# A batch pipeline of six stages instead of five, with the queries ahead of the graph's messages and the logit rows behind the head scores

**Profile.** One profiled execution on the slowest core, in us unless ns is written; L12 is line 12 of the kernel. 1 busy time (PEld: TensorE's weight loads), 2 busy tenths in 40 slices (PEclk: granted clock), 3 DMA queues, 4 the chain that ended last, 5 costly groups with the idle time before them and its releaser, 6 DMA issues.

```text
span 986.7 us, 26722 instructions
## 1 busy us (share of the span) xinstructions
PE 940.2 (95%) x10006; PEld 656.0 (66%) x10006; DVE 800.3 (81%) x1930; ACT 588.0 (60%) x1771; POOL 509.1 (52%) x617
## 2 busy tenths in 40 slices
PE   8858899999999999999999999999999999999974
PEld 3526666767777667677776776777767767777652
DVE  6888888888888888888888888888888888888742
ACT  2335556667555566665555666655556666555563
POOL 1133456565655555546555555565555554656443
PEclk9989999999999999999999999999999999999997
DMA  8423566777777766666777656667766566685452
GB/s 301 139 62 87 140 132 147 127 151 154 153 168 160 147 144 127 142 153 150 169 160 147 144 124 144 154 150 169 160 147 144 122 146 154 151 169 129 96 99 43
DMA packets 307370, 140.68 MB, mean 143 GB/s; under 512 B 270848, under 2 KB 279040, under 8 KB 307328
## 3 DMA queue, kind: packets, MB, share of 16 engines
q1 hardware_dynamic: 297024, 113.84, 51.4%
q0 software_dynamic: 9728, 25.24, 11.0%
q10 hardware_dynamic: 576, 1.05, 0.3%
HBM read 32.80 MB, written 42.01 MB: 76 GB/s over the span
## 4 chain that ended last, share of the span: by engine, by line
PE 88%; DVE 7%; issue 2%; POOL 1%; DMA 1%; ACT 0%; POOLq 0%; DVEq 0%
PE bank L1082 81%; PE bank L1217 3%; PE bank L1185 2%; PE bank L1109 1%; DVE z_junk L1023 1%; PE bank L1187 1%; DVE w_max L757 1%; PE bank L1178 1%; DVE stats L804 1%; DVE w_lo L749 1%; DVE x_mid L1011 0%; DVE xn L814 0%; DMA route<-routed_row,rank_row 0%; PE bank L1115 0%; POOL out L512 0%
## 5 line engine op out<-in xcount | busy, mean ns | idle before, releaser
L598 ACT ACTIVATE e<-bank,s_bias,unscale 128x128 f32<-128x128 f32 x512 | 229.1, 499 | 58.6 <-DVE s_bias L874 58.6
L468 POOL TENSOR_TENSOR e_s<-e,e_s 128x512 f16<-128x512 f32 x124 | 163.7, 1340 | 36.1 <-DVE xn L814 35.5
L1082 PE MATMUL bank<-sel_t,w_hi 128*128 128x128 f16 x2048 | 156.5, 219 | 2.0 <-DMA sel_t<-route 2.0
L1082 PEld LDWEIGHTS bank<-sel_t,w_hi 128*128 128x128 f16 x2048 | 126.7, 98 | 10.2 <-DMA sel_t<-route 2.5
L598 ACT ACTIVATION_READ_ACCUMULATOR e<-bank,s_bias,unscale 128x1 f32 x512 | 126.3, 247 | 0.0
L520 POOL TENSOR_TENSOR xn_s_lo<-xn,xn_s_hi 128x512 f16<-128x512 f32 x62 | 70.2, 1149 | 96.5 <-DVE alpha_lo L749 85.1
L557 ACT ACTIVATE q_t_hi<-bank 128x512 f16<-128x512 f32 x32 | 19.1, 597 | 154.6 <-PE bank L1082 154.6
L1082 PE MATMUL bank<-sel_t,w_lo 128*128 128x128 f16 x1024 | 98.9, 219 | 0.0
L870 DVE TENSOR_REDUCE s_max<-bank 128x4 f32<-128x512 f32 x128 | 87.6, 684 | 1.0 <-PE bank L1217 1.0
L452 POOL TENSOR_TENSOR var_eps<-moments,eps 128x2 f32<-128x2 f32 x64 | 12.3, 193 | 144.5 <-DVE moments L809 144.4
L545 POOL DMA_INDIRECT route<-routed_row,rank_row x64 | 64.9, 1015 | 38.9 <-issue 38.9
(11 more groups left out here) (146 smaller groups left out, 2263.3 us busy)
## 6 DMA issues: line engine op xcount, KB each, us to landing
x_in<-in_x SPq DMA_DIRECT2D x32, 512.0 KB, 4.7
out<-x_mid SPq DMA_DIRECT2D x32, 512.0 KB, 3.4
adj_in<-in_adj_t SPq DMA_DIRECT2D x32, 256.0 KB, 2.7
e_t<-e_s SPq DMA_TRANSPOSE x124
w_raw<-in_gnn_wk_t ACTq DMA_DIRECT2D x4, 256.0 KB, 5.1
w_raw<-in_gnn_wq_t SPq DMA_DIRECT2D x4, 256.0 KB, 4.8
w_raw<-in_gnn_w SPq DMA_DIRECT2D x1, 1024.0 KB, 10.5
w_raw<-in_wq SPq DMA_DIRECT2D x1, 1024.0 KB, 11.3
```

Source lines behind the costliest of these rows:

```text
L468: pool.tensor_tensor(e_s[1][:, i, :], e[:, i, :, :].rearrange("p k n -> p (k n)"), e_s[0][:, i, :], ALU.subtract).then_inc(e_lo_ready, 1)
L598: last = act.activation(e[:, i, j, :], ps_scores[i][:, j * P:j * P + P], ACT.Exp, bias=s_bias[:, h:h + 1], scale=unscale_scores, accum_out ...
L1082: last = pe.matmul(dst, lhs(l, k), rhs(r, k), start=(n == 0 and k == 0), stop=(n == 2 and k == steps - 1))
```

**Old kernel.**

| what | value |
|---|---|
| median of three runs | 988.37 us |
| profiled execution, its own time | 988.49 us |
| its span in the trace | 986.7 us |
| TensorE busy | 940.2 us (95%) |
| VectorE busy | 800.3 us (81%) |
| ScalarE busy | 588.0 us (60%) |
| GpSimd busy | 509.1 us (52%) |
| mean granted TensorE clock | 0.984 |
| TensorE busy, 400 to 600 us | 199.86 of 200 us |
| TensorE busy, 20 to 120 us | 77.15 of 100 us |
| TensorE busy, 920 to 987 us | 44.78 of 67 us |

**Computes.**

```python
# x: (32, 256, 512), adj: (32, 256, 256)
f = layernorm(x)
alpha = relu((f @ wq) @ (f @ wk)^T) * (adj != 0)
x = x + softmax(alpha, axis=1) @ (f @ weight)          # graph layer, "messages"
f = layernorm(x)
gate = sigmoid(f @ Wg)                                 # one logit for each token
idx = top_k(gate, 128)                                 # the picked half
q, k, v = (f[idx] @ W for W in (Wq, Wk, Wv))           # 16 heads of 32
o = softmax(q @ k^T / sqrt(32)) @ v @ Wo
x = x + scatter(idx, o * gate[idx])
```

**Patch.** Queries, keys and head scores move from batch t-1 to t-2, and all that follows moves one period back too; the scratch gets rows for all 32 batches. The first two periods hold no attention, and two periods behind the graph layer's last one hold attention alone, where there was one (the last, which drains the rest, remains). Weights are prepared later. In a period of the loop TensorE does the queries ahead of the messages, the whole projection, then the head scores, then the logit rows; VectorE's low half of q moves ahead of `x_mid`, and its ranks and row halves keep their place behind the low half of k. The diff, cut to that:

```diff
-        route = [nc.dram_tensor(f"route{i}", [TOKENS, ROW], fp32).ap() for i in range(2)]
+        route = nc.dram_tensor("route", [BATCHES * TOKENS, ROW], fp32).ap()
...
-                period(t, t // 2, t % 2, gnn=t < BATCHES, attn=1 <= t <= BATCHES, tail=2 <= t <= BATCHES + 1,
-                       late=3 <= t <= BATCHES + 1, past=t >= 4, nxt=t < BATCHES - 1)
+                period(t, t // 2, t % 2, gnn=t < BATCHES, attn=2 <= t <= BATCHES + 1, tail=3 <= t <= BATCHES + 2,
+                       late=4 <= t <= BATCHES + 2, past=t >= 5, nxt=t < BATCHES - 1)
...
# VectorE
-                g, a, f, h = t, t - 1, t - 2, t - 3
+                g, a, f, h = t, t - 2, t - 3, t - 4
...
+                if attn and gnn and not third(t):
+                    head_low(q_t, ps_q, q_hi_ready, q_lo_ready)
                 if gnn:
...  (x_mid, statistics, normalise, z)
                 if attn:
-                    head_low(q_t, ps_q, q_hi_ready, q_lo_ready)
+                    if not gnn or third(t):
+                        head_low(q_t, ps_q, q_hi_ready, q_lo_ready)
                     head_low(k_t, ps_k, k_hi_ready, k_lo_ready)
-                if gnn:
-                    dve.wait_ge(z_psum, g + 1)
...  (ranks and low halves of the rows, as before)
+                if gnn and not ranked_later(t):
+                    ranks(g)
+                    rows_low(g)
...
# TensorE
                     values(buf_f)
+                if attn and gnn and not third(t):
+                    pe.wait_ge(sel_t_loaded[buf_a], half_a * 16 + 16)
+                    pe.wait_ge(e_ready, f * GROUPS + 3)
+                    picked_product(3, ps_q, q_psum)
                 if gnn:
...  (messages)
                 if attn:
-                    pe.wait_ge(sel_t_loaded[buf_a], half_a * 16 + 16)
-                    if tail:
-                        pe.wait_ge(e_ready, f * GROUPS + 3)
-                    picked_product(3, ps_q, q_psum)
...
                     picked_product(4, ps_k, k_psum)
-                if late and gnn:
-                    pe.wait_ge(x_mid_ready, g * TC + 1)
...
-                    project(ps_proj, range(2))
-                    logit_rows(g)
-                    project(ps_proj, (2,)).then_inc(proj_psum, 1)
+                if late and not draining(t) and not final(t):
+                    if gnn:
+                        pe.wait_ge(x_mid_ready, g * TC + 1)
+                    pe.wait_ge(o_t_loaded, h * 16 + 16)
+                    project(ps_proj).then_inc(proj_psum, 1)
                 if attn:
                     head_scores()
+                if gnn and not ranked_later(t):
+                    logit_rows(g)
```

More of the change, by code:

```diff
@@ L272, in gnn_then_routed_attention @@
         gated_added = [sem(f"gated_added{i}") for i in range(2)]
-        WGROUPS = [(0, 2)] + [(i, i + 1) for i in range(2, NW)]
-        WCOLS = [(0, 2 * KC)] + [(2 * KC + i - 2, 2 * KC + i - 1) for i in range(2, NW)]
+        WGROUPS = [(0, 2), (2, 3), (3, 5), (5, 6), (6, 7)]
+        WCOLS = [(0, 2 * KC)] + [(2 * KC + lo - 2, 2 * KC + up - 2) for lo, up in WGROUPS[1:]]
         x_view = x.rearrange("b (c p) d -> b p c d", p=P)
@@ L301, in periods @@
                 full(half * 2 + 1, half, 1)
-            for t in range(BATCHES - 2, BATCHES + 4):
+            for t in range(BATCHES - 2, BATCHES + 5):
                 part(t)
@@ L315, in fourth, with fifth, ranked_later, ranks_older @@
             return isinstance(t, int) and t == 3
+        def fifth(t):
+            return isinstance(t, int) and t == 4
+        def ranked_later(t):
+            return isinstance(t, int) and t <= 2
+        def ranks_older(t):
+            return isinstance(t, int) and 1 <= t <= 3
+        def closing(t):
+            return isinstance(t, int) and BATCHES <= t <= BATCHES + 1
         def draining(t):
-            return isinstance(t, int) and t == BATCHES
+            return isinstance(t, int) and t == BATCHES + 1
         def final(t):
-            return isinstance(t, int) and t == BATCHES + 1
+            return isinstance(t, int) and t == BATCHES + 2
         def reused(before):
@@ L381, in turn_picked @@
                     sp.wait_ge(v_psum, b - 1)
-                sp.dma_start_transpose(sel_t_both[b % 2][:, :, :, :].rearrange("p s k n -> p (s k) n"), route_s[b % 2])\
+                rows = route[b * TOKENS:b * TOKENS + PICKED, 0:DIM].bitcast(fp16)
+                sp.dma_start_transpose(sel_t_both[b % 2][:, :, :, :].rearrange("p s k n -> p (s k) n"), rows)\
                     .then_inc(sel_t_loaded[b % 2], 16)
@@ L418, in period @@
                     turn_o(h)
-                if t == BATCHES:
+                if draining(t):
                     load_picked(f, f % 2)
-            for t in range(BATCHES + 2):
-                period(t, gnn=t < BATCHES, attn=1 <= t <= BATCHES, turned=2 <= t <= BATCHES, late=t >= 3,
+            for t in range(BATCHES + 3):
+                period(t, gnn=t < BATCHES, attn=2 <= t <= BATCHES + 1, turned=3 <= t <= BATCHES + 1, late=t >= 4,
                        nxt=t < BATCHES - 1)
@@ L462, in weight_low, with route_rows @@
                     .then_inc(w_low_by_pool, 1)
+            def route_rows(b):
+                pool.wait_ge(rank_int_ready, b + 1)
+                pool.wait_ge(xn2_lo_ready, b * TC + TC)
+                if reused(b):
+                    pool.wait_ge(route_base_ready, b)
+                pool.tensor_tensor(rank_row[:, :], rank_int[:, :], route_base[:, :], ALU.add)\
+                    .then_inc(rank_row_ready, 1)
+                pool.drain()
+                for c in range(TC):
+                    pool.indirect_dma_start(route, bass.IndirectOffsetOnAxis(
+                        ap=rank_row[:, c:c + 1].bitcast(mybir.dt.uint32), axis=0), routed_row[:, c, :], None)\
+                        .then_inc(routed, 16)
+                pool.tensor_tensor(route_base[:, :], route_base[:, :], route_step[:, :], ALU.add)\
+                    .then_inc(route_base_ready, 1)
             inverse_std(0, 0, moments1_ready, var1_ready, rstd1_ready)
@@ L471, in period @@
             def period(t, half, par, gnn, attn, tail, late, past, nxt):
-                g, f, h, p = t, t - 2, t - 3, t - 4
+                g, f, h, p = t, t - 3, t - 4, t - 5
                 if nxt:
                     inverse_std(0, g + 1, moments1_ready, var1_ready, rstd1_ready)
-                if second(t):
-                    weight_low(3)
+                if fifth(t):
+                    weight_low(6)
+                if third(t) or fourth(t):
+                    route_rows(g - 1)
                 def outputs_normalised():
@@ L491, in period @@
                     outputs_normalised()
-                if draining(t):
+                if closing(t):
                     for i in range(GROUPS):
@@ L497, in period @@
                 if past:
-                    buf, before = slot(half, par, 4)
+                    buf, before = slot(half, par, 5)
                     pool.wait_ge(gated_ready, p + 1)
@@ L514, in period @@
                         compute_op=ALU.add).then_inc(gated_added[buf], 16)
-                if gnn and not first(t):
+                if gnn and not first(t) and not second(t):
                     pool.wait_ge(alpha_lo_ready, g * TC + TC)
@@ L525, in period @@
                     e_low(f, 0)
+                if second(t):
+                    route_rows(g - 1)
+                    pool.wait_ge(alpha_lo_ready, g * TC + TC)
+                    weight_low(3)
                 if gnn:
@@ L528, in period @@
                 if second(t):
-                    pool.wait_ge(xn2_ready, g * TC + TC)
+                    pool.wait_ge(z_ready, g * TC + TC)
+                    weight_low(4)
+                if third(t):
+                    pool.wait_ge(z_ready, g * TC + TC)
                     weight_low(5)
@@ L534, in period @@
                         e_low(f, i)
-                if gnn:
-                    if tail:
[L537 to L547, removed]
+                if gnn and not ranked_later(t):
+                    route_rows(g)
             periods(period, pool.Fori)
@@ L608, in period @@
             def period(t, half, par, gnn, attn, tail, late, past, nxt):
-                g, a, f, h = t, t - 1, t - 2, t - 3
-                buf_h, half_h = slot(half, par, 3)
+                g, a, f, h = t, t - 2, t - 3, t - 4
+                buf_h, half_h = slot(half, par, 4)
                 def xqk_high(i):
@@ L682, in period @@
                         xn_high(c)
+                if gnn:
+                    high(y[0][:, 0, :], ps_y[0][:, :], y_psum, g * TC + 1, y_hi_ready)
                 if second(t):
-                    weight_high(4, 3)
-                if gnn and not first(t):
-                    high(y[0][:, 0, :], ps_y[0][:, :], y_psum, g * TC + 1, y_hi_ready)
+                    scale_weight(3, 2)
+                    for c in range(TC):
+                        xn_high(c)
                 if gnn:
@@ L697, in period @@
```

(164 more changed lines are left out.)

53 lines of the change are left out of this document (25 added, 28 removed).

**Outcome.** New time over old: 1.1012, so slower.

The changed kernel takes 1089.47 us (median of four runs, 1088.97 to 1090.17) against 989.14 us beside it: a ratio of 1.1012, with a 95% interval of 1.0989 to 1.1036. It is slower by 100 us.

A forecast was written before the change was run, and what follows sets the result against it. The prediction took TensorE as busy without a hole in the loop, with VectorE keeping up by less than a microsecond. It summed 988 + 78 (loop waits) - 3 (opening and closing) = 1063 us, range 1030 to 1086.

The forecast's parts named there:

- three terms: Whole kernel: 988 us before, plus 78 us for the loop, minus 3 us net for opening and closing.
- The loop: Periods between opening and closing: two TensorE waits, together 2.8 us in each of some 28 periods, 78 us lost.
- two waits: Loop, each period: head scores wait about 1.7 us for k's low half, graph's scores about 1.1 us for xqk.
- The second wait: Loop: ranks and row halves delay s_max 2.1 us; graph's scores, with 0.8 us to spare, wait about 1.1 us.
- The strongest rival: Loop, from the follow-up with both orders as before: it keeps most of its loss, kernel over 1050 us; no chance given.
- The opening: Kernel's start: two periods of graph work alone save about 17 us of the holes at 20 to 120 us.
- The closing: Kernel's end: one more attention-only period costs about as much as the opening's 17 us saving; both net about -3 us.
- The way to the other side: Loop: engines slide until neither wait appears, the fuller opening gains alone, about 977 us; chance of faster 0.12.

**Why the prediction was right in its direction and too low in its time.**

The forecast was 1063 us, in a range of 1030 to 1086, with 85% for slower; 1089.5 us were measured, 100 us more than before. The main cause is the new order of work in the loop, worth 82.3 us; the forecast named it. The step that failed is its closing, wrong by 22 us. The forecast added three terms to 988 us.

**The loop: about 78 us forecast, 83.8 us measured.** TensorE had no hole in the loop before, and VectorE had its results ready less than a microsecond ahead of it. The forecast named two waits. First, with the queries done ahead of the messages, TensorE has 2.7 us less to do between x_mid (the graph layer's new tokens) and the head scores, while VectorE's chain from x_mid to the low half of k stays nearly as long; the forecast said 1.7 us of waiting. The trace shows 44.0 us in 24 periods, 1.8 us each. Second, the logit rows behind the head scores keep VectorE from ranking the tokens under the projection; ranks and row halves come between the head scores and s_max (their row maxima), and the last low half of xqk, which VectorE makes behind four s_max and which the graph's scores need, is late. The forecast said 1.1 us; the trace shows 16.5 us in 24 periods, 0.7 us each.

That the two sums lie close together is in part luck. The second wait's own terms, 2.1 us and a little less 0.8 to spare, come to at least 1.3 us and not to 1.1. In the trace s_max begins 2.4 us behind the period's first product (565.87 and 563.45 us) where it began 0.7 behind it (513.08 and 512.35 us), so it moved by 1.7 us and the wait is 0.8. Against that, the forecast had only waits. They are 2.5 of the 2.99 us by which the period grew. Over the 28 periods TensorE also counts as busy for 11.5 us more, at a mean granted clock of 0.99 where it was 1.00, and this the forecast did not have.

**The two orders are the main cause of the result, shown by undoing them:** with the queries put back behind the messages the kernel took 1034.4 us, with the logit rows put ahead of the head scores 1061.6, and with both put back 1007.2, no wait of TensorE left from 200 to 900 us. So the first order costs 55.0 us, the second 27.9, and both together 82.3, nearly their sum. The strongest rival, that a sixth stage itself slows the loop (one scratch for all batches, everything a period later), falls but for 4.4 us: with six stages and the old orders 28 periods took 793.8 us, before 789.3.

The Trainium skill, in "Perfetto Trace Analysis", section "Tensor Engine Instruction (MATMUL, LD_WEIGHTS)", says that ACT (ScalarE), DVE (VectorE) and GPSIMD are strict FIFO, that is, each works through its instructions in order. The trace agrees for VectorE: head scores begun at 530.71 us were of no use to s_max until 534.17 us, behind ranks that had waited 1.40 us for their logit rows.

**The opening: about 17 us gain forecast, 19.4 us measured.** The first two periods hold graph work alone, and x_mid of batch 3 starts at 116.4 us in place of 135.8. TensorE is busy 86.0 us of the 100 from 20 to 120 us, before 77.2. No run isolates this term; it rests on the two traces, and on much the same gain in all four altered kernels (x_mid of batch 3 at 113.5 to 117.4 us).

**The closing: about 14 us loss forecast, 36.4 us measured. This is the step that failed**, worded in the forecast as "one more period of attention alone costs about as much at the end" as the opening saves. It makes 22.4 of the 26 us by which the forecast was too low. The reason given for the cost, exponentials and conversions with no graph work to hide under, was only part of it. The starts of the head scores tell the periods apart. Before the change the timeline of TensorE has these behind the last x_mid:

```profile
934.37 0.23 PE L1217 MATMUL bank<-k_t_hi,q_t_hi 32*128 32x128 f16 x4
...
952.54 0.24 PE L1217 MATMUL bank<-k_t_hi,q_t_hi 32*128 32x128 f16 x4 [1.50 <-DVE k_t_lo L747]
```

These are the waiting ones of the changed kernel, with the projection between them:

```profile
997.71 0.24 PE L1257 MATMUL bank<-k_t_hi,q_t_hi 32*128 32x128 f16 x4 [1.77 <-DVE k_t_lo L780]
...
1028.84 1.86 PE L1122 MATMUL bank<-w_hi,o_t 128*128 128x512 f16 x4 [13.84 <-DMA o_t<-o_s]
...
1052.12 0.24 PE L1257 MATMUL bank<-k_t_hi,q_t_hi 32*128 32x128 f16 x4 [1.50 <-DVE k_t_lo L780]
```

Those of the period between follow the projection at 1033.9 us. So the last period with head scores takes 18 us, as it did before, and the extra one 36 us. The timeline of VectorE shows that the inputs of its head scores were there much earlier:

```profile
1015.66 0.69 DVE L780 TENSOR_TENSOR k_t_lo<-bank,k_t_hi 128x512 f16<-128x512 f32 x1 [1.17 <-ACT k_t_hi L588]
1034.79 0.69 DVE L903 TENSOR_REDUCE s_max<-bank 128x4 f32<-128x512 f32 x1 [18.44 <-PE bank L1257]
```

The low half of k was ready at 1016.4 us, 18.6 us behind the head scores before, which is about what the other period took. For the remaining 17.5 us the head scores stood behind the projection, which the change had moved ahead of them and which waited 13.8 us for its transposed operand: SyncE issues the transposes in order, and a load of picked ids ahead of them waited 9.9 us for a scatter. Before, in its period of attention alone, the projection stood behind the head scores and the load at the end. With that load moved behind the transposes the kernel took 1079.3 us, 10.1 less, and the extra period 26 us. That much is shown. Of the 26 us, the trace of that run puts 7.3 on the projection again: the low half of k was ready at 1017.6 us, and the head scores followed the projection at 1024.8. That the projection behind the head scores would give these back was not run. The forecast had read the loop's rows line by line but had taken the closing as one lump, without following TensorE's order and SyncE's queue through it.

The way to the other side that the forecast named, VectorE and TensorE sliding against each other until neither wait appears, did not come about: both waits recur in almost every period of the trace.

**What to carry to other kernels.**

In a loop in which one engine has no hole, list for each product the chain of other engines that it waits for and how much TensorE work lies between the chain's start and its use; moving work ahead of the chain's start takes that cover away, here 2.7 us of it for a wait of 1.8 us a period. An in-order engine that waits for a small result, here logit rows, holds up everything behind it, so the producer belongs ahead of whatever else has slack. And a deeper pipeline is only as cheap as its drain: follow each engine's order and each queue through the written-out periods at the end too, as an order that cost nothing in the loop held up a transpose for 10 us there, and the head scores for 17.5.

**What the runs showed of the hardware.**

After a wait of the head scores TensorE ran on at about half speed for some 4 us in four of the 28 periods (a granted clock of 0.55 to 0.57, behind one wait of 4.4 us and three of 1.8 to 1.9); behind waits of the same 1.8 us in the others the clock stayed at 1.00. This is the view by stretches of the changed kernel (stretch, then its length, busy time and instructions of PE, PEld, DVE, ACT and POOL, granted clock, DMA share, GB/s); the head scores had waited 1.87 us until 530.71 us:

```profile
530.60:531.70 1.10, 0.99 (x50) 0.92 (x51) 0.00 (x0) 0.00 (x0) 1.10 (x2) 1.00 1.01 194
531.70:535.60 3.90, 3.90 (x22) 2.86 (x21) 3.57 (x10) 0.44 (x2) 0.69 (x3) 0.56 0.89 167
535.60:541.00 5.40, 5.40 (x69) 4.29 (x67) 4.76 (x13) 5.40 (x24) 3.04 (x5) 1.00 0.42 131
...
1028.80:1034.00 5.20, 5.16 (x20) 1.72 (x24) 0.00 (x0) 0.01 (x1) 0.00 (x0) 0.53 0.13 24
```

A granted clock of 0.56 is close to the lower of its two levels, 1.2 GHz. The price in the loop was small: that period, from x_mid at 522.48 to 554.17 us, took 31.7 us and its neighbours 31.1, as the second wait is absent from it. In the closing it was not hidden: the projection behind the wait of 13.8 us took 5.1 us, at a clock of 0.53, and takes 2.6 in the loop. The Trainium skill, in "TensorE: Matmul & The Clock Gate", section "Wait — 56ns, not 53.3ns?", gives 426.7 ns from one matmul of 512 columns to the next at 1.2 GHz and 215.7 ns at 2.4 GHz. The trace agrees: four such matmuls of that projection take 1.66 us (1028.84 to 1030.50 us), 415 ns each, and in the loop 0.86 us (526.08 to 526.94 us), 215 ns each.
